# Attention 1: probabilities as the stationary operand of the value matmuls, the context normalised by rows of queries and transposed per pair of heads

## The diff under test

In the value matmul the operands change places: a block of PT (128 keys by 128 queries) is stationary and V1 (65 columns) moves, so each of the 12 pieces becomes one to four matmuls, 36 per head, and the context comes out with the queries on the partitions, the sum as its 65th column. VectorE takes the reciprocals of these columns and multiplies the context with them while it copies it to CX. For every pair of heads TensorE transposes CX in eight blocks of 128 by 128, and ScalarE copies them to OT1 in two instructions. The copies of the sums, their way through DRAM and the scaling of OT1 are gone.

```diff
--- before.py
+++ after.py
@@ -1056,18 +1056,17 @@
         MN = sb1("MN", [P, 2, T])
         MN2 = sb1("MN2", [P, 2, T // 2])
         MT = sb1("MT", [T, 2, P], FR)
-        recip_dram = nc.dram_tensor("reciprocals", (1, S), F32, kind="Internal").ap()
-        ROWS = sb1("ROWS", [P, S])
-
-
-        F1 = ROWS
+        CX = sb1("CX", [P, T, P])
+
+
+        F1 = CX[:].rearrange("p t n -> p (t n)")
...
-        SR = sb1("SR", [P, 2, S // P])
+        RC = sb1("RC", [P, 2, 4])
 
 
 
...
...
-        SLOT_RECIP, SLOT_SCALE = 4, 10
+        SLOT_CTX = (3, 4)
@@ -1146,9 +1144,7 @@
 
             return (B_O if t % 2 else B_PJ, 2) if isinstance(g, int) and g == 0 else (B_PJ, 1)
 
-        def sum_row(hh):
-
-            return slice(HD1, HD1 + 1) if hh % 2 == 0 else slice(HD1 + 32, HD1 + 33)
+        O_HALF = PS[:, B_O, 0:NT * (HD1 + 1)].rearrange("p (t e) -> p t e", t=NT)
 
@@ -1168,18 +1164,6 @@
                             sp.wait_ge(m_copied, h + 1)
                             sp.dma_start(QL[HD1:HD1 + 1, slot, :].bitcast(F32),
                                          MT[0:T, slot % 2, :].bitcast(F32)).then_inc(m_loaded, 16)
-                        h, slot, _s, _g = head_at(i, p, hh, -1)
-                        if real(h, NHEAD):
-                            row = ROWS[sum_row(slot)]
-                            sp.wait_ge(sum_copied, 2 * h + 2)
-                            sp.dma_start(SR[:, 0, :], row).then_inc(sum_spread, 16)
-
-                            sp.wait_ge(recip_done, h + 1)
-                            sp.dma_start(recip_dram.rearrange("o (p c) -> (o p) c", p=P), SR[:, 1, :]
-                                         ).then_inc(recip_stored, 16)
-                            sp.wait_ge(recip_stored, 16 * h + 16)
-                            sp.dma_start(ROWS[0:HD1, :], recip_dram.to_broadcast([HD1, S])
-                                         ).then_inc(recip_loaded, 16)
                 load_group(sp, 0, 0)
                 sp.dma_start(C1T, din["cos1"].rearrange("(t p) d -> p t d", p=P)).then_inc(t1_loaded, 16)
                 sp.dma_start(S1T, din["sin1"].rearrange("(t p) d -> p t d", p=P)).then_inc(t1_loaded, 16)
@@ -1250,10 +1234,10 @@
                         pe.wait_ge(expd, NC1 * n + c + 1)
                     if j == 0:
                         ge(pe, o_copied, 2 * n + half)
-                        ge(pe, sum_copied, 2 * n + half)
                     end = j == NT * (half + 1) - 1
-                    ins = nc.tensor.matmul(PS[0:HD1 + 1, B_O, first - half * 512:512], V1[:, p, j, :], PT[:, at:at + w],
-                                           start=(j == 0), stop=end)
+                    for x in range(w // P):
+                        ins = nc.tensor.matmul(O_HALF[:, first // P - NT * half + x, :], PT[:, at + x * P:at + (x + 1) * P],
+                                               V1[:, p, j, :], start=(j == 0 and x == 0), stop=end)
                     if end:
                         ins.then_inc(o_done, 1)
 
@@ -1280,11 +1264,24 @@
                                                   ROT1[:, t, NQ - HD1:NQ + HD1], ID[:])
                     ins.then_inc(k_turned, 1)
 
+                def turn_ctx(h, b):
+                    pe.wait_ge(o_copied, 2 * h + b + 1)
+                    if b == 0:
+                        ge(pe, m_copied, at_most(h + HEADS_MT + 2, NHEAD))
+                    else:
+                        ge(pe, q_split, at_most(2 * (h + HEADS_Q) + 2, 2 * NHEAD))
+                    for t in range(NT):
+                        ins = nc.tensor.transpose(PS[:, B_PJ if b else B_T, t * P:(t + 1) * P],
+                                                  CX[:, NT * b + t, :], ID[:])
+                    ins.then_inc(ctx_turned, 1)
+
                 def turn_q(h, g, n, slot, b, hh):
                     if b == 0 and hh != PJ_HH:
                         ge(pe, m_copied, n + HEADS_MT + 1)
                     if b == 1:
                         ge(pe, q_split, 2 * h)
+                    if hh % 2 == 0:
+                        ge(pe, ctx_stored, n + b - 1)
                     if hh == PJ_HH:
                         pe.wait_ge(k_split, 2 * g + 1 + b)
                     for t in range(NT * b, NT * b + NT):
@@ -1423,6 +1420,8 @@
                             for piece in VALUES.get(c, []):
                                 if real(n, NHEAD):
                                     values(n, p, piece)
+                            if hh % 2 == 0 and c in SLOT_CTX and real(h, NHEAD):
+                                turn_ctx(h, SLOT_CTX.index(c))
                             if hh == PJ_HH and real(i + 1, G1):
                                 if c < T:
                                     project(i + 1, 1 - p, c)
@@ -1490,24 +1489,16 @@
                     v.tensor_tensor(QL[0:HD1, slot, dst], PS[0:HD1, B_PJ if b else B_T, :],
                                     QH[0:HD1, slot, dst].bitcast(F32), ALU.subtract).then_inc(q_split, 1)
 
-                def rows_of(pair, hh, cols):
-                    return OT1[HD1 * (hh % 2):HD1 * (hh % 2) + HD1, bass.ds(pair, 1), cols]
-
-                def copy_outputs(n, pair, hh, half):
-                    dve.wait_ge(o_done, 2 * n + half + 1)
-                    v.tensor_scalar(rows_of(pair, hh, slice(half * 512, half * 512 + 512)),
-                                    PS[0:HD1, B_O, :].unsqueeze(1), 1.0, None, ALU.mult).then_inc(o_copied, 1)
-
-                def reciprocals(n):
-                    dve.wait_ge(sum_spread, 16 * n + 16)
-                    ge(dve, o_scaled, n)
-                    v.reciprocal(SR[:, 1, :], SR[:, 0, :]).then_inc(recip_done, 1)
-
-                def scale(n, pair, hh):
-                    dve.wait_ge(o_copied, 2 * n + 2)
-                    dve.wait_ge(recip_loaded, 16 * n + 16)
-                    v.tensor_tensor(rows_of(pair, hh, slice(0, S)), rows_of(pair, hh, slice(0, S)),
-                                    ROWS[0:HD1, :].unsqueeze(1), ALU.mult).then_inc(o_scaled, 1)
+                def copy_outputs(n, hh, half):
+                    u = 2 * n + half
+                    dve.wait_ge(o_done, u + 1)
+                    v.reciprocal(RC[:, half, :], O_HALF[:, :, HD1]).then_inc(o_recip, 1)
+                    if hh % 2 == 0:
+                        ge(dve, ctx_turned, n + half - 1)
+                    dve.wait_ge(o_recip, u + 1)
+                    v.tensor_tensor(CX[:, NT * half:NT * half + NT, HD1 * (hh % 2):HD1 * (hh % 2) + HD1],
+                                    O_HALF[:, :, 0:HD1], RC[:, half, :].unsqueeze(2).to_broadcast([P, NT, HD1]),
+                                    ALU.mult).then_inc(o_copied, 1)
 
                 def step(i, p):
                     for hh in range(HPG):
@@ -1520,16 +1511,10 @@
                             if hh == PJ_HH + 1 and c == 0 and real(h, NHEAD):
                                 lower_q(h, k, 1)
                             h, k, s, g = head_at(i, p, hh, -1)
-                            pair = HPG // 2 * i + (hh - 1) // 2
-                            if real(h, NHEAD):
-                                if c == SLOT_COPY[1]:
-                                    copy_outputs(h, pair, k, 1)
-                                if c == SLOT_RECIP:
-                                    reciprocals(h)
-                                if c == SLOT_SCALE:
-                                    scale(h, pair, k)
+                            if c == SLOT_COPY[1] and real(h, NHEAD):
+                                copy_outputs(h, k, 1)
                             if c == SLOT_COPY[0] and real(n, NHEAD):
-                                copy_outputs(n, HPG // 2 * i + hh // 2, hh, 0)
+                                copy_outputs(n, hh, 0)
                             if hh == PJ_HH and real(i + 1, G1):
                                 if c < T:
                                     bias(i + 1, 1 - p, c)
@@ -1667,11 +1652,10 @@
                     ge(act, m_loaded, 16 * (h - 1))
                     nc.scalar.activation(MT[:, s, :], PS[0:T, B_T, 0:P], ACT.Copy).then_inc(m_copied, 1)
 
-                def copy_sums(n, hh, half):
-                    act.wait_ge(o_done, 2 * n + half + 1)
-                    ge(act, sum_spread, 16 * (n - 1))
-                    nc.scalar.activation(ROWS[sum_row(hh), half * 512:half * 512 + 512], PS[HD1:HD1 + 1, B_O, :],
-                                         ACT.Copy).then_inc(sum_copied, 1)
+                def copy_ctx(h, pair, b):
+                    act.wait_ge(ctx_turned, h + b)
+                    nc.scalar.activation(OT1[:, bass.ds(pair, 1), b * 512:b * 512 + 512],
+                                         PS[:, B_PJ if b else B_T, :].unsqueeze(1), ACT.Copy).then_inc(ctx_stored, 1)
 
                 def upper_k(g, p, b):
                     ge(act, scored, NC1 * HPG * (g - 1))
@@ -1697,10 +1681,8 @@
                             if c == SLOT_MT and real(h, NHEAD):
                                 copy_maxima(h, k % 2)
```

(15 more changed lines are left out.)

## The computation

```python
def _L1_attn_ref(x, Wq, bq, Wk, bk, Wv, bv, Wo, bo, key_weights):
    ...
    scores = jnp.einsum('bkgsd,bktd->bkgst', qg, k) * SCALE
    scores = scores * key_weights.reshape(1, NUM_KV, GROUP, 1, 1)
    causal = jnp.tril(jnp.ones((S, S), bool))
    scores = jnp.where(causal, scores, -jnp.inf)
    a = jax.nn.softmax(scores, axis=-1)
    o = jnp.einsum('bkgst,bktd->bkgsd', a, v)
    o = o.reshape(B, NUM_HEADS, S, HEAD_DIM).transpose(0, 2, 1, 3).reshape(B, S, NUM_HEADS * HEAD_DIM)
    return o @ Wo.T + bo
```

## The kernel as it stood

| what | value |
|---|---|
| median of the timed runs | 1531.14 us (1529.59 to 1531.78) |
| the profiled execution's own time | 1531.76 us |
| its span in the trace | 1530.0 us |
| TensorE matmul (PE) busy | 1394.1 us, 91% |
| TensorE weight load (PEld) busy | 1069.0 us, 70% |
| VectorE (DVE) busy | 990.1 us, 65% |
| ScalarE (ACT) busy | 660.4 us, 43% |
| GpSimd (POOL) busy | 450.8 us, 29% |
| value matmuls (PE PS<-PT,V) | 768 records, 290.4 us busy |

### Profiler output for the unedited kernel

One profiled execution on the slowest core, in us unless ns is written; L12 is line 12 of the kernel. 1 busy time (PEld: TensorE's weight loads), 2 busy tenths in 40 slices (PEclk: granted clock), 3 DMA queues, 4 the chain that ended last, 5 costly groups with the idle time before them and its releaser, 6 DMA issues. The chain is left out here.

```text
span 1530.0 us, 25722 instructions
## 1 busy us (share of the span) xinstructions
PE 1394.1 (91%) x7427; PEld 1069.0 (70%) x7427; DVE 990.1 (65%) x2233; ACT 660.4 (43%) x1776; POOL 450.8 (29%) x1081
## 2 busy tenths in 40 slices
PE   4789998799999999997898999999999999999979
PEld 4578887688888888886775655565556555655557
DVE  5545554588888888886256676767676767676311
ACT  2223332355555555555013454545445454545400
POOL 2231321445544455542011222222222223231100
PEclk9989999899999999999899999999999999999989
DMA  6634330110000100000100002010100010001000
GB/s 180 151 89 120 105 95 0 32 32 17 28 18 15 31 15 30 17 0 16 29 4 16 4 12 59 15 31 16 30 14 30 14 30 14 30 15 42 16 20 21
DMA packets 48612, 55.69 MB, mean 36 GB/s; under 512 B 17704, under 2 KB 43264, under 8 KB 48544
## 3 DMA queue, kind: packets, MB, share of 16 engines
q1 hardware_dynamic: 48544, 54.91, 12.9%
HBM read 53.32 MB, written 1.31 MB: 36 GB/s over the span
## 5 line engine op out<-in xcount | busy, mean ns | idle before, releaser
L1452 DVE TENSOR_REDUCE MN<-PS 128x1 f32<-128x512 f32 (+3 forms) x384 | 209.5, 553 | 138.2 <-PE PS L1236 92.1
L1663 ACT ACTIVATE PT<-PS 128x512 f32<-128x512 f32 (+3 forms) x384 | 185.6, 490 | 256.9 <-PE PS L1219 253.7
L1255 PE MATMUL PS<-PT,V 128*65 128x512 f32 (+3 forms) x768 | 290.4, 487 | 5.0 <-ACT ROWS L1673 2.9
L1217 PE MATMUL PS<-QH,KHL 128*128 128x512 f32 (+3 forms) x384 | 202.8, 528 | 0.0
L1794 POOL TENSOR_SCALAR_AFFINE_SELECT PT<-PT 128x128 f32<-128x128 f32 x256 | 86.5, 345 | 357.6 <-ACT PT L1663 357.0
L1255 PEld LDWEIGHTS PS<-PT,V 128*65 128x65 f32 x768 | 95.1, 139 | 81.1 <-issue 53.0
L1233 PE MATMUL PS<-KHL,QH 128*128 128x512 f32 (+3 forms) x384 | 136.2, 356 | 5.0 <-DVE MN L1452 4.7
L901 ACT ACTIVATE PB<-PS,MX 128x256 f32<-128x256 f32 x128 | 60.9, 476 | 183.2 <-DVE MX L824 183.2
L1219 PE MATMUL PS<-QL,KH 65*128 65x512 f32 (+3 forms) x384 | 133.5, 348 | 0.0
L1782 POOL TENSOR_TENSOR TMP<-RAW,T 128x160 f32<-128x160 f32 x128 | 67.4, 548 | 172.8 <-DVE RAW L1464 107.7
L606 DVE TENSOR_TENSOR BIG<-BIG 128x512 f32<-128x512 f32 x48 | 39.3, 818 | 99.6 <-ACT BIG L575 90.4
(11 more groups left out here) (238 smaller groups left out, 3411.3 us busy)
## 6 DMA issues: line engine op xcount, KB each, us to landing
WR<-in_w SPq DMA_DIRECT2D x24, 384.0 KB, 3.4
ROWS<-reciprocals SPq DMA_DIRECT2D x32, 256.0 KB, 3.4
BIG<-routing_weights SPq DMA_DIRECT2D x16, 384.0 KB, 5.5
BR<-in_b SPq DMA_DIRECT2D x24, 192.0 KB, 3.5
BIG<-routing_weights SPq DMA_DIRECT2D x16, 256.0 KB, 4.8
BIG<-in_gate_t SPq DMA_DIRECT2D x8, 384.0 KB, 5.4
BIG<-in_up_t SPq DMA_DIRECT2D x8, 384.0 KB, 6.0
BIG<-in_down_t SPq DMA_DIRECT2D x8, 384.0 KB, 6.4
```

Of the source, the lines that this page charges most:

```text
L1217: nc.tensor.matmul(bank, KHL[:, p, j * P:(j + 1) * P], QH[:, hh, first:first + w], start=True, stop=False)
L1255: ins = nc.tensor.matmul(PS[0:HD1 + 1, B_O, first - half * 512:512], V1[:, p, j, :], PT[:, at:at + w], start=(j == 0), stop=end)
L1452: v.tensor_reduce(dst, PS[:, B_M + c % 2, 0:w], AX, ALU.max, negate=True).then_inc(m_reduced, 1)
L1663: nc.scalar.activation(PT[:, at:at + w], PS[:, B_ST + c % 3, 0:w], ACT.Exp).then_inc(expd, 1)
```

## On the chip

Change in run time: +1.6%.

The changed kernel takes 1554.86 us, the median of four runs (1551.49 to 1558.17), against 1530.54 us of the kernel before, measured beside it. The ratio is 1.0158, with a 95% interval of 1.0131 to 1.0185. It is slower by about 24 us. The profiled execution took 1552.79 us with a span of 1551.0 us, 21.0 us more than the span before.

The account below looks back on a forecast made before the run. TensorE was taken to set the pace in the heads, so its added work costs full time. 6 + 14 - 6.5 - 2, about 12 us slower, gave 1543 us, with a range of 1526 to 1572 us.

Parts of the forecast that it names:

- the forecast of slower: Whole kernel: slower by about 12 us, at a chance of 0.78, against 0.15 for faster and 0.07 for same.
- the exchange of operands gains nothing: Value matmuls in the heads: 7.9 us per head instead of 7.74, about 0.2 us more each, 6 us in all.
- The way to a faster kernel: Value matmuls: short records overlap better, at 0.09 us each, taking 1.4 us from each head, giving about 1497 us; faster 0.15.
- the fewer waits: TensorE: fewer waits for copies may give 2 us.
- the transposes cost their full time: Eight new transposes per pair of heads on TensorE: four take about 0.45 us in a row, 32 such sets add 14 us.
- the end: Last values to output projection: 9.2 us, mostly sums through DRAM, become about 2.5 us, 6.5 us gained.
- loads and streams that overlap badly: Value matmul records: the case that the upper side of the range, up to 1572 us, was to hold.

## Review

### Why the forecast of slower was right, and what its sum missed

**The main cause.** The kernel became slower by 24 us in the timed runs and by 21.0 us in the two profiles. Two losses of about the same size make it so: of the 21.0 us, 14.2 come at the two jumps back of TensorE's loop over the heads, and 14.8 from the work of TensorE in the heads, which the transposes and the records of the exchanged operands make longer; 8.4 are given back behind the last head, with 0.4 at the start. At the jumps the branch of TensorE took 3.73 and 3.76 us instead of 0.21, and the clock then stood at half for 13.65 us each time. With TensorE's loop written out, and nothing else changed, the kernel took 1539.85 us instead of 1554.86 us; the same edit in the kernel before gained nothing (1534.6 us against 1532.12).

**Right: the exchange of operands gains nothing.** The prediction priced a record of 65 moving columns by the load of its 128x128 stationary block, at about 0.11 us, and so expected 0.2 us more per head. The trace of the changed kernel has 0.113 us per record. The Trainium skill, page "TensorE: Matmul & The Clock Gate", section "LDWEIGHTS (loading the stationary operand)", puts a load at its columns divided by 1.2 GHz, 107 ns for 128 columns; the trace is near it, with 113 ns. At 0.113 us the 72 records of a head come to 8.1 us against 7.74 before, 0.4 us more. What the kernel lost was less: with the transposes left out and TensorE's loop written out, four heads took 79.06 us, against 78.56 in the kernel before with its loop written out, 0.13 us per head. TensorE was busy for 1.36 us longer in these four heads (78.25 against 76.89 us), and stood idle for 0.86 us less. So the closeness to 0.2 us is in part luck: the records cost more than that, and shorter waits hid it. The way to a faster kernel that the prediction named, 0.09 us per record, did not occur.

**Too small: the fewer waits.** The prediction gave 2 us for fewer waits of TensorE for copies. From the first head to the last values TensorE waited for 4.2 us before for the copies of the context and of the row of sums, and for no copy of the context after. Its waits for the lower part of the keys, which VectorE makes, fell from 5.4 to 1.5 us as well; together that is 8.1 us.

**Right: the transposes cost their full time.** Expected were 0.9 us per pair of heads, 14 us in all. With TensorE's loop written out, four heads take 80.80 us with the transposes and 79.06 without: 0.87 us per pair, 14 us over 16 pairs.

**Right in direction, too small: the end.** The prediction expected 6.5 us from the way of the sums through DRAM. The time from the last values to the output projection fell from 9.3 to 2.3 us, and the whole end by 8.4 us. The other 1.5 us fit the clock: before, it was at a mean of 0.52 from 1462.0 to 1472.6 us, and the first 16 records of the output projection took 5.17 us, where the next 16 took 3.62; after, it is at 1.00 there.

**Missed: the jumps of the loop.** The sum had no term for them. It counted what more instructions cost in the stream and not what they cost where the loop jumps back. One pass of TensorE's loop grew from 696 weight loads and as many matmuls to 1112 of each. Its branch took 0.21 us before and 3.73 and 3.76 us after, and TensorE had nothing to issue for 1.9 to 2.0 us each time. That this goes with the size of the pass was shown in the kernel before: with its value matmuls cut into blocks of 128 columns, 1080 loads per pass and the old order of operands, the branches took 3.65 and 3.77 us. That the pause is the fetch of the pass's first instructions is read from the traces: the instruction queue q8 moved 28 packets before, 59 after and 58 in the cut kernel. In each of the six long branches (changed kernel, cut kernel, changed kernel with 128 columns) one of its packets starts 0.9 to 1.1 us after the branch and ends 1.4 to 1.5 us before the branch does; in the kernel before, none moves from 1063 to 1404 us. No run separates the fetch from the branch. The Trainium skill, page "Runtime: NRT & Kernel Launch", section "Instruction fetch mechanics", says the like of a taken branch whose target is outside the current window of two pages: execution waits for a DMA. The long passes agree with it. The pass of before does not, with 1392 loads and matmuls and 304 instructions of the sequencer: it is longer than two of the section's blocks of 256 instructions, and jumps in 0.21 us. It does fit the room for 2,048 instructions that the section gives TensorE; the passes of the changed and the cut kernel, 2224 and 2160 loads and matmuls, do not fit it.

**Missed: the clock behind the jumps.** Behind each pause TensorE ran at 1.2 instead of 2.4 GHz for 13.65 us. The pause alone does not do this: the cut kernel, with 128 moving columns, had the same pauses and dips of 0 and 3.41 us, and took 1538.99 us. In the changed kernel with 128 moving columns instead of 65, the pauses stayed, the dips were 3.41 us and none, and the time was 1542.78 us. The extra cost at the two jumps, against heads elsewhere in the same kernel, was 16.3 us in the changed kernel, 5.9 us in the cut one, 5.7 us with 128 columns and 2.1 us before. So of the 14.2 us about 4 go with the size of the pass alone, and about 10 came only with the records of 65 columns. Each of these sums is read from one profiled execution; the 12 us between 1554.86 and 1542.78 us bear out the size.

**What the sum was worth.** Without the jumps the difference would have been 21.0 - 14.2 = 6.8 us, where 12 were forecast; the kernel with its loop written out was 7.7 us slower than the kernel before, so the forecast of slower did not hang on the jumps. With them the time lies 12 us above the forecast of 1543 us and inside the range by luck, as the range was not given for this: it was widened for loads and streams that overlap badly, and at 0.113 us per record they overlap well.

**Open.** What lets the clock fall in one execution and not in another is not settled, and each kernel has one profiled execution. With the loop written out, records of 65 columns met a dip of 13.65 us in the first head, behind waits of about 0.7 and 1.0 us that the changed kernel's profile has without a dip. With the transposes left out as well, dips of 10.24 and 13.65 us stood in heads 12 and 20, right behind the jumps of the other engines' loops, behind waits of 0.43 to 0.82 us. So writing the loop out removes the pauses and shortened the time, and it doesn't keep the clock up by itself. No run tried a loop of one group per pass, which would halve the pass.

### To carry to other kernels

Where a change multiplies the instructions of an engine inside a hardware loop, look at the branch of that loop and at the idle time behind it in the trace, in a kernel that does nothing but add the instructions: here 14 of 21 us lay at two jumps, and writing the loop out took back 15 us. Price a matmul with few moving columns by the load of its stationary block, and look at the granted clock as well as at busy time. Exchanging the operands to get rows of queries was worth it only behind the last head, where a way through DRAM lay open; in the heads both the exchange and its transposes cost time.

### What the runs showed of the hardware that was not expected

- A branch of TensorE's loop takes 0.21 us with 1392 loads and matmuls in the pass, and 3.47 to 3.85 us with 2160 or 2224.
- Moving 128 columns instead of 65 behind the same 128x128 load made the kernel faster, 1542.78 against 1554.86 us, although a head without a dip became longer by 0.1 us: in its profile the clock stayed full but for 3.41 us of the heads, where it had been at half for 27.3 us.
- Half clock came behind waits of only 0.46 and 0.47 us in the kernel without transposes, and not behind a pause of 1.90 us in the kernel with cut value matmuls.
